# Pairwise dot products of 64 features: new beginning and end, packing gathered on GpSimd, stores issued by SyncE among its loads

## What was changed

- Packing: GpSimd copies all rows of a store group, upper and lower pieces in turn; ScalarE copies none of them any more, except rows of the last half groups.
- Stores: SyncE issues the four stores of store group n in its loop of loads, behind the load of unit 8(n+3)+6; the last three groups go out behind the last load. The tiles `upper` and `lower` still have two buffers, so GpSimd's packing of group n waits for the landing of group n-2.
- Beginning: VectorE writes a tile of zeros, on which TensorE runs five matmuls of 128x512; the first unit is loaded in two halves; semaphores are raised ahead (`moved`, `evicted`), so that TensorE's first pass needs no code of its own; grams follow one unit behind the transposes in place of two, and the last pass stands behind the loop as straight code.
- End: for the last half groups ScalarE copies both `lower` halves, GpSimd `upper` of the first, VectorE `upper` of the second; ScalarE issues the last store of `lower` itself.

```diff
-    FIRST = rows_of(0, 0, 9)
-    REST = rows_of(0, 9, HF)
-    MIXED = [piece for pair in zip(REST, LOWER) for piece in pair] + LOWER[len(REST):]
-    NF, NP = len(FIRST), len(MIXED)
-
-    FIRST_AT = {5: (0, 1), 7: (2, 3), 9: (4,)}
+    MIXED = [piece for pair in zip(UPPER, LOWER) for piece in pair] + [UPPER[-1]]
+    NP = len(MIXED)
+
+    STORE_AT = SU - 1
...
                 pack(pool, nc.gpsimd.tensor_copy, packed, n * NP, s, 0, SG, MIXED)
-                pool.wait_ge(packed, (n + 1) * NP)
-                pool.wait_ge(packed_first, (n + 1) * NF)
-                for half in range(2):
-                    store_half(pool, stored[s], turn, s, 0, SG, half)
...
-            pack(pool, nc.gpsimd.tensor_copy, packed, (STORES - 1) * NP, QS - 1, 0, SG - 1, REST)
+            pack(pool, nc.gpsimd.tensor_copy, packed, (STORES - 1) * NP, QS - 1, 0, SG - 1, UPPER)
...
         def _(sp):
+            def store(turn, s):
+                sp.wait_ge(packed, (turn * QS + s + 1) * NP)
+                for half in range(2):
+                    store_half(sp, stored[s], turn, s, 0, SG, half)
+
             def body(turn):
                 for k in range(BODY):
-                    if not (known(turn) and k < XS):
+                    if known(turn) and turn * BODY + k == 0:
+                        c = FPP // 2 * D
+                        sp.dma_start(x_sb[:, 0, 0:c], x_units[0, :, 0:c]).then_inc(loaded_head, 16)
+                        sp.dma_start(x_sb[:, 0, c:], x_units[0, :, c:]).then_inc(loaded[0], 16)
+                        continue
+                    if not (known(turn) and turn * BODY + k < XS):
                         sp.wait_ge(transposed, 2 * (turn * BODY + k - XS + 1))
                     sp.dma_start(x_sb[:, k % XS, :], x_units[turn * BODY + k]).then_inc(loaded[k % XS], 16)
-
-            turns(sp, body)
+                    n = k // SU - 3
+                    if k % SU == STORE_AT - 1 and not (known(turn) and turn * QS + n < 0):
+                        store(turn + n // QS, n % QS)
...
             t, s = TURNS - 1, QS - 1
+            store(t - 1, s)
+            store(t, s - 1)
             sp.wait_ge(packed_low[0], len(LOWER))
             store_half(sp, stored_last, t, s, 0, 1, 1)
-            sp.wait_ge(packed, (STORES - 1) * NP + len(REST))
-            sp.wait_ge(packed_first, STORES * NF)
+            sp.wait_ge(packed, (STORES - 1) * NP + len(UPPER))
             store_half(sp, stored_last, t, s, 0, 1, 0)
-            sp.wait_ge(packed_low[1], len(LOWER))
-            store_half(sp, stored_last, t, s, 1, 2, 1)
             sp.wait_ge(packed_up, len(UPPER))
             store_half(sp, stored_last, t, s, 1, 2, 0)
...
-            def body(turn):
-                for k0 in range(0, PBODY, STEP):
-                    for k in range(k0, k0 + STEP):
-                        transpose_unit(turn, k)
-                    if not (known(turn) and turn * PBODY + k0 < STEP):
-                        for k in range(k0 - STEP, k0):
-                            gram_unit(turn, k)
-
+            def step(turn, k0):
+                for k in range(k0, k0 + STEP):
+                    transpose_unit(turn, k)
+                for k in range(k0 - 1, k0 + STEP - 1):
+                    gram_unit(turn, k)
+
+            pe.wait_ge(zeroed, 1)
+            for n in range(WARM):
+                nc.tensor.matmul(gram_ps[:, 0, 0:P // PAIRS, :], zeros[:, :], zeros[:, :], start=True, stop=True)
             pe.wait_ge(ident_ready, 1)
-            body(0)
-            with pe.Fori(1, PTURNS) as turn:
-                body(turn)
-            for k in range(PBODY - STEP, PBODY):
-                gram_unit(PTURNS - 1, k)
+            pe.wait_ge(loaded_head, 16)
+            pe.wait_ge(moved, 2)
+            pe.sem_inc(begun, 1)
+            transposes(0, 0, FPP // 2)
+            pe.wait_ge(loaded[0], 16)
+            pe.sem_inc(begun, 1)
+            transposes(0, FPP // 2, FPP)
+            transpose_unit(0, 1)
+            gram_unit(0, 0)
+            with pe.Fori(0, PTURNS - 1) as turn:
+                for k0 in range(STEP, STEP + PBODY, STEP):
+                    step(turn, k0)
+            for k0 in range(STEP, PBODY, STEP):
+                step(PTURNS - 1, k0)
+            gram_unit(PTURNS - 1, PBODY - 1)
...
-                    for behind, only in FIRST_AT.items():
-                        if k % SU == behind % SU:
-                            pack_first(turn, k // SU - 1 - behind // SU, SG, only)
...
-            pack_first(t, s - 1, SG, FIRST_AT[9])
+            act.wait_ge(padded, 1)
             act.wait_ge(swapped, GROUPS - 1)
             act.wait_ge(stored[s], t * 64)
             pack(act, nc.scalar.copy, packed_low[0], 0, s, 0, 1, LOWER)
-            pack_first(t, s, 1)
             act.wait_ge(swapped, GROUPS)
             pack(act, nc.scalar.copy, packed_low[1], 0, s, 1, 2, LOWER)
+            act.wait_ge(packed_low[1], len(LOWER))
+            store_half(act, stored_last, t, s, 1, 2, 1)
```

More of the change, by code:

```diff
@@ L36, in build @@
     PTURNS = UNITS // PBODY
+    WARM = 5
     assert BODY % XS == BODY % XTS == PBODY % XS == PBODY % XTS == PBODY % GS == 2 * PBODY % TS == 0
@@ L78, in build @@
         ident = sb("ident", [P, P])
+        zeros = sb("zeros", [P, P])
         xt_ps = ctx.enter_context(nc.psum_tensor("xt_ps", [P, TS, FPP, HP], fp32))
@@ L83, in build @@
         ident_ready = sem("ident_ready")
+        zeroed = sem("zeroed")
         padded = sem("padded")
+        loaded_head = sem("loaded_head")
         loaded = [sem(f"loaded{s}") for s in range(XS)]
@@ L92, in build @@
         packed = sem("packed")
-        packed_first = sem("packed_first")
         packed_up = sem("packed_up")
@@ L164, in body @@
                         sp.wait_ge(transposed, 2 * (turn * BODY + k - XS + 1))
                     sp.dma_start(x_sb[:, k % XS, :], x_units[turn * BODY + k]).then_inc(loaded[k % XS], 16)
-            turns(sp, body)
+                    n = k // SU - 3
+                    if k % SU == STORE_AT - 1 and not (known(turn) and turn * QS + n < 0):
+                        store(turn + n // QS, n % QS)
+            body(0)
+            body(1)
+            with sp.Fori(2, TURNS) as turn:
+                body(turn)
@@ L180, in _ @@
             for s in range(QS):
-                sp.wait_ge(stored[s], 64 * (TURNS - (s == QS - 1)))
+                sp.wait_ge(stored[s], 64 * (TURNS - s))
             sp.wait_ge(stored_last, 64 * SG)
@@ L185, in _, with transposes @@
         def _(pe):
[L186 to L191, removed]
+            def transposes(k, t0, t1):
+                for t in range(t0, t1):
                     for half in range(2):
@@ L198, in transpose_unit @@
                             last.then_inc(transposed, 1)
+            def transpose_unit(turn, k):
+                pe.wait_ge(loaded[k % XS], 16 * (turn * (PBODY // XS) + k // XS + 1))
+                pe.wait_ge(moved, 2 * (turn * PBODY + k) + 2)
+                pe.sem_inc(begun, 1)
+                transposes(k, 0, FPP)
             def gram_unit(turn, k):
-                pe.wait_ge(moved, 2 * (turn * PBODY + k + 1))
-                if not (known(turn) and turn * PBODY + k < GS):
-                    pe.wait_ge(evicted, turn * PBODY + k - GS + 1)
+                pe.wait_ge(moved, TS + 2 * (turn * PBODY + k + 1))
+                pe.wait_ge(evicted, turn * PBODY + k + 1)
                 for m in range(PAIRS):
@@ L209, in gram_unit @@
                 last.then_inc(grams, 1)
-            def body(turn):
-                for k0 in range(0, PBODY, STEP):
-                    for k in range(k0, k0 + STEP):
-                        transpose_unit(turn, k)
-                    if not (known(turn) and turn * PBODY + k0 < STEP):
-                        for k in range(k0 - STEP, k0):
-                            gram_unit(turn, k)
-            pe.wait_ge(ident_ready, 1)
-            body(0)
-            with pe.Fori(1, PTURNS) as turn:
-                body(turn)
-            for k in range(PBODY - STEP, PBODY):
-                gram_unit(PTURNS - 1, k)
+            def step(turn, k0):
[6 more added lines that the diff above has]
+                nc.tensor.matmul(gram_ps[:, 0, 0:P // PAIRS, :], zeros[:, :], zeros[:, :], start=True, stop=True)
+            pe.wait_ge(ident_ready, 1)
+            pe.wait_ge(loaded_head, 16)
[3 more added lines that the diff above has]
+            pe.wait_ge(loaded[0], 16)
+            pe.sem_inc(begun, 1)
+            transposes(0, FPP // 2, FPP)
[7 more added lines that the diff above has]
+            gram_unit(PTURNS - 1, PBODY - 1)
         @block.scalar
@@ L233, in move_half @@
                 nc.scalar.copy(dst, xt_ps[:, (2 * k + half) % TS, :, :].rearrange("d t c -> d c t")).then_inc(moved, 1)
[L235 to L243, removed]
             def body(turn):
@@ L248, in body @@
                         move_half(turn, k, half)
-                    for behind, only in FIRST_AT.items():
```

(14 more changed lines are left out.)

## The program it belongs to

```python
gram = jnp.einsum('bfd,bgd->bfg', x, x)   # x: (2048, 64, 128) fp32
return gram[:, _IU, _JU]                  # _IU, _JU = np.triu_indices(64, k=1)
```

## Where the time went without the edit

| | |
|---|---|
| time, median of 3 runs | 233.8 us (233.65 to 234.24) |
| the profiled execution | 233.53 us, its span 231.6 us |
| TensorE busy | 207.6 us (90%), 6144 matmuls and transposes |
| GpSimd busy | 173.9 us (75%) |
| ScalarE busy | 179.9 us (78%), of that 131.8 us moves `xt_sb<-xt_ps` |
| VectorE busy | 161.4 us (70%) |
| DMA | 83.80 MB, mean 362 GB/s |
| TensorE busy from 80 to 120 us | 40.00 of 40 us; DMA 411 GB/s |

### One profiled run, no edit

How to read it: one execution, slowest core, us unless ns; L and a number is a source line. 1 busy time by engine, 2 the same in 40 slices (tenths; PEclk the granted TensorE clock), 3 DMA queues, 4 the chain that set the end, 5 groups by cost and what they waited for, 6 DMA issues and landing times.

```text
span 231.6 us, 15062 instructions
## 1 busy us (share of the span) xinstructions
PE 207.6 (90%) x6144; PEld 197.4 (85%) x6144; DVE 161.4 (70%) x178; ACT 179.9 (78%) x369; POOL 173.9 (75%) x498
## 2 busy tenths in 40 slices
PE   2995979999999999999999999999999999999500
PEld 2885979999999999999999999999899989999500
DVE  0054847777788777777777887777677787777991
ACT  3654568897969698888979696988789696978992
POOL 1000295988979798988889797989889796988880
PEclk9999999999999999999999999999999999999965
DMA  6999869999999999999999999999999999995075
GB/s 249 417 411 408 301 228 337 302 415 399 402 412 411 410 408 414 399 415 412 415 410 404 411 414 415 401 416 410 415 368 418 382 401 407 372 354 147 3 200 156
DMA packets 22670, 83.80 MB, mean 362 GB/s; under 512 B 3136, under 2 KB 3744, under 8 KB 22656
## 3 DMA queue, kind: packets, MB, share of 16 engines
q1 hardware_dynamic: 18816, 68.15, 74.5%
q0 software_dynamic: 3840, 15.49, 19.3%
HBM read 67.11 MB, written 16.52 MB: 361 GB/s over the span
## 4 chain that ended last, share of the span: by engine, by line
PE 65%; DMA 23%; ACT 5%; issue 3%; SPq 1%; ACTq 0%
PE gram_ps L207 41%; PE xt_ps L194 25%; DMA x_sb<-x 23%; ACT lower L133 3%; ACT upper L133 1%; SPq L165 1%; ACT xt_sb L233 0%; ACTq L126 0%; SPq L164 0%; ACTq L242 0%
## 5 line engine op out<-in xcount | busy, mean ns | idle before, releaser
L233 ACT COPY xt_sb<-xt_ps 128x512 f32<-128x512 f32 x256 | 131.8, 599 | 44.7 <-PE xt_ps L194 44.5
L207 PE MATMUL gram_ps<-xt_sb 128*64 128x64 f32 x4096 | 134.5, 224 | 1.8 <-issue 1.8
L207 PEld LDWEIGHTS gram_ps<-xt_sb 128*64 128x64 f32 x4096 | 125.6, 138 | 6.3 <-issue 2.0
L278 DVE COPY gram_sb<-gram_ps 128x512 f32<-128x512 f32 x128 | 84.3, 678 | 59.8 <-PE gram_ps L207 59.8
L133 POOL COPY upper<-square 128x216 f32<-128x216 f32 (+5 forms) x192 | 90.0, 469 | 36.3 <-DVE square L288 35.7
L194 PE MATMUL xt_ps<-ident,x_sb 64*128 64x64 f32 x2048 | 81.2, 229 | 8.2 <-DMA x_sb<-x 5.8
L194 PEld LDWEIGHTS xt_ps<-ident,x_sb 64*128 64x128 f32 x2048 | 71.9, 142 | 13.7 <-issue 9.2
L288 DVE STREAM_TRANSPOSE square<-gram_sb 128x2048 f32<-128x2048 f32 x32 | 74.0, 2311 | 3.8 <-POOL lower L133 3.2
L133 POOL COPY lower<-square 128x124 f32<-128x124 f32 (+3 forms) x240 | 70.0, 292 | 3.7
L133 ACT COPY upper<-square 128x252 f32<-128x252 f32 (+6 forms) x80 | 46.9, 586 | 1.2
L114 POOL DMA_DIRECT2D out<-upper x30 | 16.1, 540 | 11.0 <-ACT upper L133 8.4
## 6 DMA issues: line engine op xcount, KB each, us to landing
x_sb<-x SPq DMA_DIRECT2D x128, 512.0 KB, 8.7
out<-upper POOLq DMA_DIRECT2D x30, 380.0 KB, 6.1
out<-lower POOLq DMA_DIRECT2D x30, 124.0 KB, 7.3
out<-upper SPq DMA_DIRECT2D x4, 190.0 KB, 2.4
out<-lower SPq DMA_DIRECT2D x4, 62.0 KB, 2.7
```

The lines of the kernel that those rows point to most:

```text
L207: last = nc.tensor.matmul(gram_ps[h * F:(h + 1) * F, k % GS, :, m], xb, xb, start=True, stop=True)
L233: nc.scalar.copy(dst, xt_ps[:, (2 * k + half) % TS, :, :].rearrange("d t c -> d c t")).then_inc(moved, 1)
L278: nc.vector.tensor_copy(gram_sb[:, g % 2, :, m:m + PAIRS], gram_ps[:, k % GS, :, :]).then_inc(evicted, 1)
```

## Measured

New time over old: 1.024, so slower.

The changed kernel takes 239.97 us (median of 4 runs, 237.69 to 240.44) against 233.76 us before: ratio 1.024 over all runs (the two medians alone give 1.027), 95% interval 1.0211 to 1.0268. It is slower by about 6 us. The profiled execution took 240.44 us with a span of 238.6 us, 7.0 us more than the span before.

The account below looks back on a forecast made before the run. TensorE was taken to bound the middle, the DMA nearly so, at an unchanged pace. Savings of 2 us (start), 2 us (stops) and 1 us (loads), less 1.5 us at the end, gave 3.5 us faster: 230.3 us, range 226.5 to 235.0.

Parts of the forecast that it names:

- the beginning: Start of the kernel and the loop's first pass: 4 us saved, 2 us by starting earlier and 2 us by less stopping.
- the end: After the last full group: late packing and 17 upper pieces on GpSimd outweigh about 3 us relief of ScalarE; 1.5 us lost.
- the middle: Middle of the run: TensorE's and the DMA's pace stays; one store group fewer under the loads counts 1 us saved.
- the new start: Kernel start: grams one unit behind, a half-loaded first unit and five warm-up matmuls save 2 us.
- shorter stops: Loop's first pass: of TensorE's two stops of 2.34 and 1.43 us, together 3.8 us, 2 us counted as saved.
- The loop's exit: New straight code behind the loop: TensorE may stop there too; no size of its own given.
- Loads relieved by one store group: During the loads: one store group fewer goes out under them, counted as 1 us saved.
- GpSimd's packing: Each store group on GpSimd: 9.4 us rises to 12.0 us with the moved rows, just inside 12.7 us.
- strongest way to be slower: In the loop: SyncE stalls on a store with loads behind it, about 0.5 us in each of 13 groups, about 236 us.

## Review

### Why the prediction was wrong

The main cause of the loss is the place of the stores in SyncE's order, store group n behind the load of unit 8(n+3)+6, together with GpSimd's longer packing: with the stores three units earlier and nothing else changed, the kernel took 236.22 instead of 239.97 us, which is 3.75 of the 6.2 us. The rest is about what it costs that SyncE issues the stores among its loads at all: that alone, in the kernel before, cost 1.3 us (ratio 1.0065) with the stores at the place of the change and 2.4 us (1.0095) three units earlier. The changed kernel with its stores given back to GpSimd was not run, so this second share is inferred.

- **Forecast: 3.5 us faster, 230.3 us, at most 235.0.** Measured: 239.97 us. The sum had a gain of 5 us at the beginning and in the loads, and a loss of 1.5 us at the end. The gain didn't come, and the loss was twice as large. In the profiled execution, whose span grew by 7.0 us, the beginning came out 5.5 us worse than counted (1.5 lost in place of 4 won), the middle 2.5 us (1.5 lost in place of 1 won), the way out of the loop 1.1 us and the end 1.4 us (2.9 lost in place of 1.5).
- **The beginning, counted as 4 us won (2 us by the new start, 2 us by shorter stops): the step that failed most.** The changed kernel's third swap (VectorE's transposing of the products of four units) ends at 37.35 us, 1.5 us later than before (35.85). Four things in its trace took the gain. The stops in which TensorE waits for nothing visible were expected to fall from 3.8 to about 1.8 us; 2.58 us remained in the loop's first pass. With the first load in two halves the second unit was late: TensorE began its transposes at 7.99 us, in the kernel before at 5.57 us, and from 3.5 to 4.5 us the DMA moved 129 GB/s, before 397. The warm-up brought no full pace: TensorE idled for 2.4 us before 7.99, and then its first 32 gram matmuls took 1.90 us and the next 26 transposes 1.57, where the full pace of later is 1.01 and 0.93; that is 1.5 us lost, and in the kernel before, in whose first grams 64 took 2.57 instead of 2.02 us, about 0.55. (The profile's granted clock reads 1.00 in both.) And behind the stop of 2.06 us the granted clock fell, as this table of the changed kernel shows by stretch (us, busy us of PE, PEld, DVE, ACT, POOL, then granted clock, DMA share, GB/s):

```profile
16.00:20.00 4.00, 1.94 (x49) 1.80 (x45) 0.63 (x1) 1.33 (x3) 0.00 (x0) 0.85 1.01 405
20.00:26.00 6.00, 5.48 (x131) 5.09 (x130) 4.04 (x5) 2.05 (x4) 0.00 (x0) 0.81 0.69 233
26.00:40.00 14.00, 13.93 (x426) 13.28 (x423) 9.93 (x11) 9.09 (x18) 8.98 (x24) 1.00 0.86 317
```

  A part of the stretch from 16 to 26 us went at 1.2 GHz instead of 2.4 (taken microsecond by microsecond, the granted clock reads 0.50 from 19 to 22 us). There 53 gram matmuls took 2.73 us, where 64 take 2.02 at the full clock, and 32 transposes 1.66 us instead of 1.15: together 1.6 us lost (2.73 - 53 x 2.02/64, and 1.66 - 1.15). The kernel before had a stop of 2.34 us in its loop's first pass too, and a granted clock of 1.00 from 20 to 26 us, so such a stop doesn't always bring the clock down. Nor is the fall a matter of the new beginning: with the beginning of before put back into the changed kernel, a stop of 2.28 us was followed by a granted clock of 0.57 from 22 to 24 us. The kernel before with this beginning alone had stops of 1.07 and 1.14 us, no fall, and swaps 0.2 us late; it still took 235.06 us, 0.57% more than before. So the beginning is worth nothing, and what it costs differs from trace to trace.

  The stops have a companion in the traces that the forecast did not use. The page of the profile lists a DMA queue of instructions, q8, with six packets, and the trace has the time of each (16 KB, about 1 us). In the changed kernel two of them started at 15.78 and 22.06 us, and TensorE stopped from 16.24 to 18.30 and from 24.01 to 24.53; in the kernel before they started at 19.62 and 29.68 us, and it stopped from 19.74 to 22.08 and from 30.55 to 31.98. In all three traces with this beginning the stops stand at the same places of TensorE's program, behind 213 and 336 matmuls. So TensorE probably waited for its own code there; other packets, as those of 23.94 and 34.24 us in the kernel before, had no stop beside them, and no run tests this.
- **The loop's exit, mentioned but given no term of its own.** The last two swaps lie 5.93 us apart, before 4.85; TensorE stops in the straight code behind the loop, as its timeline of the changed kernel shows at its last matmuls:

```profile
219.38 2.25 PE L221 MATMUL gram_ps<-xt_sb 128*64 128x64 f32 x69 [0.44 <-issue]
```

  That stop is 0.44 of the 1.1 us. In the kernel before with the new beginning alone, which has the same straight code, there was no such stop and the two swaps lay 4.73 us apart, so this is no fixed cost of the code either.

- **Loads relieved by one store group, counted as 1 us won: the sign was wrong.** The load waits came earlier, at 138 us instead of 164. In the kernel before with only the issuing moved to SyncE they came at 133 and 149 us; with the new beginning and GpSimd's stores at 178. All six kernels in which SyncE issues the stores wait for loads before 150 us, the two in which GpSimd issues them only behind 160; a turn of eight units with such a wait takes 13.1 us or more instead of 12.7. GpSimd packing more isn't the reason, since it comes with the old division of the rows too. The DMA moved 411 GB/s before and 409 after between 80 and 120 us. That agrees with "DMA: Bandwidth & Descriptors" of the Trainium skill, section "Issuing engines are not separate DMA queues": whichever engine issues, the transfers share the same 16 DMA engines. The chain shows SyncE busy with four stores between two loads, from 125.85 to 127.75 us, before the load that TensorE then waits for. But with the stores three units earlier the middle was not better. Mere lateness of the stores does not explain it: in the kernel before with SyncE issuing at that earlier place, the stores of the fourth store group were issued at 79.88 us, 2.1 us later than by GpSimd (77.74), and yet the load waits began at 133 us. Whether the one queue, SyncE's time for issuing or the packets do the harm stays open.
- **GpSimd's packing, forecast at 12.0 us.** It took 11.34 us, inside the 12.7 us of two store groups' distance. This step was right. The forecast's strongest way to be slower, SyncE held up in the loop by a store whose packing isn't done, didn't come about: the last packing whose store stands in the loop ended at about 201.0 us (189.66 and 11.3), and SyncE issued its store at 204.80. The kernel became slower in another way.
- **The end, counted as 1.5 us lost: right mechanism, too small.** Expected was that the last whole packing begins late because its buffer waits for a store behind loads, and that the upper pieces of the last half group follow on GpSimd. It began 3.7 us behind its swap, took about 11.5 us (216.04 to 227.5), and the 17 pieces took 6.6 us more; the end behind the last swap grew from 10.95 to 13.9 us, a loss of 2.9 us. Both parts are needed. With the stores three units earlier the packing began with its swap and the end took 9.7 us, less than before, with all rows still packed by GpSimd. With the late stores but the old division of the rows (in the kernel before, with its own beginning and end) it took 10.6 us.

### What to carry to other kernels

When stores move behind loads in one engine's order, the place decides when their buffers come free: lay the landing, not the issue, beside the moment when the next writer wants the buffer, above all for the last group, which has nothing to hide behind. A share taken from an engine with time to spare (ScalarE) and put on the one that closes the kernel (GpSimd) can be paid at the end, even where it fits the pace of the middle: here neither the longer packing nor the late stores lengthened the end without the other (9.7 and 10.6 us behind the last swap), and both together did (13.9). And a gain at the beginning that rests on removing stops whose releaser the profile doesn't show should not be counted before such a stop has been seen to go.

### What was not expected of the hardware

Five warm-up matmuls of 128x512 kept TensorE busy from 1.07 to 3.57 us, and yet sixteen transposes at 7.99 us took 1.12 us, as long as at 8.26 us in the kernel before without any warm-up. An issue by SyncE, 0.33 us in the median, took up to 2.08 us for a store of `lower` in the changed kernel. And the same edit of the beginning met stops of 2.06 and 0.52 us in the changed kernel and of 1.07 and 1.14 us in the kernel before with nothing else changed, with the granted clock falling only in the first. In the eight traces of this case it fell behind stops of 2.06, 2.07 and 2.28 us and did not behind stops of 2.34 and 2.55 us.
